# Four attention stages: context turned behind the values, statistics two slots on, entries' weights two slots sooner, zeros by DMA, queries normed ahead of sums

## The edit

- attn0: `turn_back` (TensorE) runs at the end of its slot, behind the transposes and values, instead of among the projections ahead of them; ScalarE copies the high part of a weight block one slot later.
- xattn0: `add_x` (VectorE) is parted: the statistics run two slots after the sum with x, and GpSimd's `norm` two slots later too.
- attn1: x is turned three slots earlier (`T_SLOT` 11 to 8), the entries' weights are projected two slots earlier (`W_SLOT` 12 to 10) and right behind the unit's projection; on VectorE their logits come at the end of the slot, and less-max, shares and sums in slots of their own. GpSimd's wait and clears in the last slots go.
- xattn1: the padded buffers are cleared by four DMAs from a new input of zeros (0.5 + 0.5 + 0.5 + 2 MB), issued when the last projections are out, ahead of the feed-forward weights; on VectorE `queries_in` and `queries_normed` come ahead of the row statistics and of the second sum.

```diff
@@ -347,8 +347,6 @@
                     v_half(b, 1)
-                if b and s == CW1:
-                    turn_back(b - 1, 1)
                 if b + 1 < B and s == TURN:
@@ -359,12 +357,17 @@
                     v_half(b + 1, 0)
-                if b < B and s == CW0:
-                    turn_back(b, 0)
                 if b + 1 < B and s == CHUNK1:
...
+            def behind(b, s):
+                if b and s == CW1:
+                    turn_back(b - 1, 1)
+                if b < B and s == CW0:
+                    turn_back(b, 0)
@@ -383,6 +386,7 @@
                     values(n - 3)
+                behind(n // NH, n % NH)
@@ -450,8 +454,8 @@
                 beside(n // NH, n % NH)
-                if n in SPLIT_SLOT:
-                    copy_high(SPLIT_SLOT.index(n))
+                if n - 1 in SPLIT_SLOT:
+                    copy_high(SPLIT_SLOT.index(n - 1))
@@ -1537,6 +1541,8 @@
+        def row_stats():
             norm_stats(nc, g, after, r, st, mv, NT, var_ready)
@@ -1571,7 +1577,10 @@
                     add_x(b - 1)
+                if b > 0 and n == Z + 2:
+                    row_stats()
         add_x(B - 1)
+        row_stats()
@@ -1625,7 +1634,7 @@
                     round_in(*e)
-                if b > 0 and n == Z + 1:
+                if b > 0 and n == Z + 3:
                     norm(b - 1)
@@ -1709,7 +1718,7 @@
-    T_SLOT, W_SLOT, E_SLOT, C_SLOT = 11, 12, 16, 20
+    T_SLOT, W_SLOT, E_SLOT, C_SLOT = 8, 10, 16, 20
     FIRST_UNITS = 6
@@ -1908,6 +1917,10 @@
                 project(bu, u)
+            if b is not None and b + 1 < B and n == W_SLOT:
+                pe.wait_ge(ring_out, place[b + 1, "t", 0] + 1)
+                pe.wait_ge(pj_out, b * NU + n + FIRST_UNITS)
+                entry_weights(b + 1)
             bm, m = pair_behind(slot, 6)
@@ -1916,10 +1929,6 @@
                 turn(e)
-            if b is not None and b + 1 < B and n == W_SLOT:
-                pe.wait_ge(ring_out, place[b + 1, "t", 0] + 1)
-                pe.wait_ge(pj_out, b * NU + n + FIRST_UNITS)
-                entry_weights(b + 1)
             if b is not None and b + 1 < B and n == E_SLOT:
@@ -2025,7 +2034,7 @@
                 heads(b, head_of(n))
-            if b is not None and b + 1 < B and n == W_SLOT:
+            if b is not None and b + 1 < B and n == W_SLOT + 2:
                 entry_exps(b + 1)
@@ -2103,6 +2112,8 @@
+        def entry_less_max():
             after(nc.vector.tensor_reduce(lmax, w4, AX_X, ALU.max))
@@ -2187,6 +2198,7 @@
         entry_logits(0)
+        entry_less_max()
         dve.wait_ge(g.d_bias_loaded[0], 16)
@@ -2219,8 +2231,6 @@
                 unit_normed(bu, u)
-            if coming and n == W_SLOT:
-                entry_logits(b + 1)
             bu, u = unit_behind(slot, 0)
@@ -2229,10 +2239,16 @@
+            if coming and n == W_SLOT:
+                entry_logits(b + 1)
             if coming and n == W_SLOT + 1:
+                entry_less_max()
+            if coming and n == W_SLOT + 2:
                 entry_shares(b + 1)
-            if coming and W_SLOT + 2 <= n < W_SLOT + 2 + HC:
-                entry_sums(b + 1, n - W_SLOT - 2)
+            if coming and W_SLOT + 4 <= n < W_SLOT + 4 + HC:
+                entry_sums(b + 1, n - W_SLOT - 4)
             if coming and n == E_SLOT + 1:
@@ -2331,11 +2347,7 @@
                 sparse_out(bm, m)
-            if slot == LAST - 3:
-                pool.wait_ge(ring_ps, place[B - 1, "u", LAST_TURNED] + 1)
-                pool.wait_ge(pj_ps, B * NU)
-            if slot - LAST in (-3, -2, -1, 0, 1):
+            if slot - LAST in (0, 1):
                 next(ahead)
@@ -2591,7 +2603,7 @@
         act.wait_ge(kt_ps, 1)
-        act.wait_ge(cleared, 1)
+        act.wait_ge(cleared, 16)
         for i in (0, 1):
@@ -2650,7 +2662,7 @@
             dve.wait_ge(v_ps, half + 1)
-            dve.wait_ge(v_cleared, 1)
+            dve.wait_ge(v_cleared, 16)
             for odd in range(2):
@@ -2705,14 +2719,14 @@
         dve.wait_ge(krq, 1)
-        dve.wait_ge(kp_cleared, 1)
+        dve.wait_ge(kp_cleared, 32)
         rms(kp, ks, krs, gk, kp_ready)
...
         dve.wait_ge(kt_ps, 1)
-        dve.wait_ge(cleared, 1)
+        dve.wait_ge(cleared, 16)
         for i in (2, 3):
@@ -2729,22 +2743,29 @@
                 queries_in(b + 1)
-            sums(b, 0)
+            if b:
+                row_stats()
+            else:
+                sums(b, 0)
             if b + 1 < B:
                 queries_meansq(b + 1)
+            if b:
+                sums(b, 0)
+            if b + 1 < B:
+                queries_normed(b + 1)
             sums(b, 1)
...
             nc.vector.reciprocal(rs, rs)
-            if b + 1 < B:
-                queries_normed(b + 1)
             nc.vector.drain()
...
         add_x(B - 1)
+        row_stats()
@@ -2756,15 +2777,7 @@
-        nc.gpsimd.memset(kp, 0.0)
-        nc.gpsimd.memset(qp, 0.0).then_inc(kp_cleared, 1)
-        yield
-        nc.gpsimd.memset(kT[:, 0:2], 0.0)
-        yield
-        nc.gpsimd.memset(kT[:, 2:4], 0.0).then_inc(cleared, 1)
-        yield
         root(kms, 1, krs, kssum, krq)
-        nc.gpsimd.memset(v, 0.0).then_inc(v_cleared, 1)
         yield
@@ -2780,7 +2793,14 @@
-    return Stage(tensor, scalar, vector, gpsimd), normed
+    def clear(sp, zeros):
+        sp.dma_start(kp.rearrange("p t n -> p (t n)"), zeros[:, 0:NT * NH * 32]).then_inc(kp_cleared, 16)
+        sp.dma_start(qp.rearrange("p t n -> p (t n)"), zeros[:, 0:NT * NH * 32]).then_inc(kp_cleared, 16)
+        sp.dma_start(v, zeros[:, 0:B * H]).then_inc(v_cleared, 16)
+        sp.dma_start(kT.rearrange("p c n -> p (c n)"), zeros[:, 0:NQ * B * 4 * SC]).then_inc(cleared, 16)
+    return Stage(tensor, scalar, vector, gpsimd), normed, clear
@@ -3016,16 +3036,20 @@
+        d_in = d
...
             d, used, d_rows, d_left = attn1(nc, g)
-            e, e_rows = xattn1(nc, g, d_rows, d_left)
+            e, e_rows, e_clear = xattn1(nc, g, d_rows, d_left)
             f, _, store = ffn(nc, g, "f_", 1, e_rows)
...
                     load_xattn1(sp)
-                    for signal, count in used:
+                    for signal, count in used[0:2]:
                         sp.wait_ge(signal, count)
+                    e_clear(sp, d_in["zeros"])
+                    sp.wait_ge(*used[2])
                     load_gates(sp, 1)
@@ -3134,6 +3158,7 @@
+    z["zeros"] = np.zeros((P, 4 * B * 4 * SC), np.float32)
     ct = i["ctx_2048"].reshape(B * SC, H).T
```

## The computation

```python
x = _layernorm(x + _L0_attn_ref(x, ...))    # 16 heads of 16, causal
x = _layernorm(x + _L0_xattn_ref(x, ctx_2048, ...))    # fp8-rounded inputs, self and cross core
x = _layernorm(x + _L0_ffn_ref(x, ...))    # 64 experts, top 6
x = _layernorm(x + _L1_attn_ref(x, ...))    # sparse entries + local window
x = _layernorm(x + _L1_xattn_ref(x, ctx_2048, ...))    # 16 heads of 16, 64 keys
x = _layernorm(x + _L1_ffn_ref(x, ...))    # 8 experts, top 2
...
def _L1_attn_ref(...):
    q = apply_rope(rmsnorm(q, qn_w), pos)
    w_log = (hidden_states @ Wcmp + bcmp).reshape(Bq, C, RATIO)
    w_cmp = jax.nn.softmax(w_log, axis=-1)
    entries = jnp.einsum('bcr,bcrh->bch', w_cmp, hidden_states.reshape(Bq, C, RATIO, HID))
    ck = apply_rope(rmsnorm(entries @ Wk + bk, kn_w), block_ends)
    cv = entries @ Wv + bv
    ...
    merged = (ctx_sparse + ctx_local) * 0.5
...
def _L1_xattn_ref(...):
    q = rms_norm(x @ Wq + bq, gq).reshape(b, -1, n, d)
    k_img = rms_norm(ctx_img @ Wk_img + bk_img, gk_img).reshape(b, -1, n, d)
    ...
    img_x = _attend(q, k_img, v_img)
    ...
    return out @ Wo + bo
```

## Where the time went without the edit

| what | before |
|---|---|
| median of 3 runs (lowest to highest) | 1715.15 us (1713.02 to 1718.06) |
| the profiled execution: its time / its span | 1715.92 us / 1714.1 us |
| TensorE / VectorE / ScalarE / GpSimd busy, share of the span | 91% / 62% / 45% / 45% |
| 0 to 215 us (attn0): TensorE busy / granted clock, share of full | 180.72 us / 0.97 |
| 270 to 700 us (most of xattn0) | 403.06 us / 1.00 |
| 760 to 900 us (ffn) | 135.51 us / 1.00 |
| 1024 to 1149 us (the second batch of attn1) | 113.45 us / 0.96 |
| 1398 to 1440 us (the tail of attn1) | 33.00 us / 0.92 |
| 1440 to 1530 us (most of xattn1) | 84.36 us / 0.87 |
| 1530 to 1714 us (ffn) | 177.21 us / 0.98 |

### One profiled run, no edit

The page is one execution under the profiler, slowest core; times in us unless marked ns, Lnnn a source line. Parts: engine busy times, 40 slices in busy tenths (PEclk is TensorE's granted clock), DMA queues, the critical chain, the costliest instruction groups (busy, mean ns, idle before and its releaser), DMA issues. The chain is left out here.

```text
span 1714.1 us, 23674 instructions
## 1 busy us (share of the span) xinstructions
PE 1552.1 (91%) x7370; PEld 1128.9 (66%) x7370; DVE 1057.9 (62%) x2782; ACT 774.9 (45%) x1900; POOL 776.3 (45%) x908
## 2 busy tenths in 40 slices
PE   7989769999999999999986889989989988999998
PEld 6888547877777777647463556656656667854646
DVE  4798447777777776633314777777767765653331
ACT  3565357878778777310102444444444444321010
POOL 4996245656656665201013656656746662210101
PEclk9999979999999999999998999999999999899999
DMA  8443383322322330610022000000000021000000
GB/s 307 173 177 153 122 362 123 123 99 99 123 108 78 136 123 24 237 61 1 1 88 62 1 1 1 1 1 1 1 1 1 1 112 50 1 1 1 13 1 13
DMA packets 37196, 127.68 MB, mean 74 GB/s; under 512 B 6128, under 2 KB 22768, under 8 KB 24400
## 3 DMA queue, kind: packets, MB, share of 16 engines
q1 hardware_dynamic: 37072, 126.17, 19.6%
HBM read 104.14 MB, written 22.02 MB: 74 GB/s over the span
## 5 line engine op out<-in xcount | busy, mean ns | idle before, releaser
L126 POOL TENSOR_TENSOR x_and_work<-x_and_work 128x512 f32<-128x512 f32 (+1 forms) x22 | 23.5, 1069 | 414.2 <-DVE x_and_work L118 413.7
L1788 PE MATMUL ps<-big,x_and_work 128*128 128x512 f32 x384 | 187.6, 613 | 2.4 <-DVE big L2126 2.4
L804 ACT ACTIVATE x_and_work<-ps 128x512 f32<-128x512 f32 (+1 forms) x68 | 40.6, 597 | 237.4 <-PE ps L699 237.4
L1813 PE MATMUL ps<-consts,x_and_work 128*128 128x128 f32 x532 | 87.7, 289 | 59.3 <-POOL x_and_work L1770 23.2
L1600 POOL TENSOR_TENSOR x_and_work<-x_and_work 128x512 f32<-128x512 bf16 x64 | 74.0, 1156 | 141.5 <-DVE x_and_work L1643 141.5
L920 DVE TENSOR_TENSOR x_and_work<-ps,x_and_work 128x512 f32<-128x512 f32 (+1 forms) x66 | 45.6, 691 | 138.7 <-PE ps L705 137.9
L699 PE MATMUL ps<-x_and_work,side 128*128 128x512 f32 (+1 forms) x272 | 130.2, 601 | 0.0
L1813 PEld LDWEIGHTS ps<-consts,x_and_work 128*128 128x128 f32 x532 | 62.9, 146 | 101.3 <-POOL x_and_work L1770 42.8
L1216 PE MATMUL ps<-ring,xq 128*128 128x512 f32 x384 | 117.9, 438 | 11.5 <-issue 6.8
L705 PE MATMUL ps<-x_and_work,side 128*128 128x512 f32 (+1 forms) x272 | 128.2, 594 | 0.0
L734 PE MATMUL ps<-big,x_and_work 128*128 128x256 f32 (+1 forms) x544 | 125.5, 388 | 0.0
(11 more groups left out here) (331 smaller groups left out, 4119.0 us busy)
## 6 DMA issues: line engine op xcount, KB each, us to landing
ring<-blocks SPq DMA_DIRECT2D x48, 1024.0 KB, 4.9
blocks<-ring SPq DMA_DIRECT2D x20, 1024.0 KB, 3.9
wproj<-blocks SPq DMA_DIRECT2D x8, 1024.0 KB, 12.5
side<-in_f_wg SPq DMA_DIRECT2D x2, 2112.0 KB, 8.9
side<-in_f_wu SPq DMA_DIRECT2D x2, 2112.0 KB, 12.3
big<-in_b_wproj SPq DMA_DIRECT2D x1, 4096.0 KB, 29.1
big<-in_f_wd SPq DMA_DIRECT2D x2, 2048.0 KB, 13.8
big<-in_b_wq SPq DMA_DIRECT2D x1, 2048.0 KB, 13.0
```

The costliest lines, as they stand in the source:

```text
L1788: last = nc.tensor.matmul(ps[:, PJ_BANK[u % 2], :], xT[:, b % 2, c, t * P:(t + 1) * P], wt[:, c, cols], start=c == 0, stop=c == HC - 1)
L1813: last = nc.tensor.transpose(ps[:, BANK[n % 2], a * P:(a + 1) * P], tile, ident)
```

## Forecast, written ahead of the run

Outside the feed-forward stages, the prediction took hand-overs between engines in fixed slots as the limit. Terms of -9, -6, -5 and -2 us sum to -22 us, less one for collisions: 1694 us, 8 times in 10 between 1681 and 1706.

## Timing with the edit

Faster: a run takes 1.1% less time than it did.

The changed kernel takes 1698.25 us (median; 1694.17 to 1701.91) against 1716.61 us (four runs, 1713.02 to 1719.21): a ratio of 0.9889, 95% interval 0.9867 to 0.9911, so 1.1% or some 19 us faster. Its profiled execution is the shortest of its four, 1694.17 us, with a span of 1692.0 us, 22.1 us shorter than that of before.

A forecast was written before the change was run, and what follows sets the result against it.

The forecast's parts named there:

- collisions: Whole kernel: 1 us taken off the forecast gain of 22 us for new collisions.
- the entries' weights: Sparse attention, three turns between batches: VectorE's 3.30 us waits go, two thirds of 9.9 us counted: -6 us.
- the first attention stage: First attention stage: ScalarE's 20.0 us and TensorE's 8.7 us of waits, a third of 28.7 counted: -9 us.
- cross attention: Cross attention: first round's 1.18 us wait for normed queries goes, later rounds lose most of the gain: -2 us.
- no more clears on GpSimd: Sparse attention's tail: zeros by DMA remove stretched VectorE operations and a 0.90 us clear on the chain: -5 us.
- late zeros: Rival: 3.5 MB of zeros land some 20 us late, padded keys wait: about 1728 us; slower by over 0.3%: 0.04.

## Afterwards

### Why the prediction was right

The forecast was 1694 us: four terms of 9, 6, 5 and 2 us, less one for collisions, off the time before. 1698.25 us were measured, 19 us (1.1%) faster. The direction and the size were right, but two of the four terms failed in their reason (the entries' weights and the first attention stage) and a third (cross attention) came by the clock; that the sum came out so near is in part luck. Where one term was too large others were too small, and a good part of the gain is TensorE's clock, which no term named: the granted clock (the share of full clock that the profile records, over the whole span) was 0.961 to 0.966 in the runs of the kernel before and 0.970 to 0.973 in those of the changed one. An estimate from the two profiled executions, span times the missing share (1714.1 us at 0.966, 1692.0 us at 0.973), puts up to 12.6 of their 22.1 us down to it.

**Main cause: no more clears on GpSimd.** With GpSimd's clears put back alone the kernel takes 1708.44 us and loses 10.6 of the 19 us (ratio to before 0.9951 in place of 0.9889, intervals apart). The mechanism was the forecast one: in the last slots of the sparse attention stage two operations of VectorE, one of them on 2 elements a partition, took 2.17 and 2.46 us, until the clears beside them ended, TensorE waited 3.86 us for them, and behind the wait ran eight matmuls in 3.74 us that take 1.99 us otherwise. The Trainium skill, "SBUF — State Buffer" under "Who interferes with whom", says that a tensor_scalar of VectorE can take the port pair that it shares with GpSimd, and that the one who comes second blocks for the other's whole instruction. The trace agrees in the blocking and shows more of it than one instruction: the operation of 2.17 us began while a GpSimd instruction ran, and ended 0.02 us behind the second of two clears that followed without a pause. The term was put at 5 us, as 4 us of stretched operations and 0.9 us of a clear on the chain. In the traces these last slots are 6.1 us shorter than before, and 8.1 us shorter than with the clears put back: the term left out the lower clock that goes with TensorE's wait (0.93 before, 0.89 with the clears put back, 1.00 in the changed kernel). The rival of the forecast, late zeros, did not come: 2 MB landed 10.2 us after their issue, and VectorE did not wait for them.

**The entries' weights, forecast 6 us: right in kind, too much in the stage, more in the end.** VectorE's three waits of 3.30 us for these weights between batches are gone, 9.9 us together, yet the middle of the sparse attention stage became only 4.1 us shorter, and with this part put back alone 2.6 us longer. The step that failed is that two thirds of the waits are time. The earlier slots made new waits: the three projections behind the entries' keys and values now wait 2.4 us each for VectorE to take those out of the buffer `ps`, 0.58 to 1.25 us before, and three others wait 0.45 to 1.58 us for the logits, so that TensorE waits 10.7 us there in place of 2.4; and behind the longest of them four matmuls take up to 3.44 us, against 1.99 us. By the time, this part is worth 8.6 us (1706.17 us with it put back, ratio 0.9939, intervals just apart), of which 4.6 us lie in the trace of the following stage, at a lower granted clock (0.85 against 0.91).

**The first attention stage, forecast 9 us: too much, and the time shows none of it.** Its reason was that ScalarE waited 20.0 us for VectorE's cuts and TensorE 8.7 us for the context, and that a third of both is time. ScalarE's share was none: its wait for the cut was only exchanged for one for the maxima behind it (40.9 to 63.1 us), and VectorE ends both. A wait that is taken from an engine which then waits for the same other engine is no time. TensorE's wait for the context fell from 8.7 to 0.7 us while its next one, ahead of the values, grew from 6.0 to 8.7 us; the 5.3 us that are left are what the stage became shorter in the trace, where TensorE was busy 156.4 us both times. Its idle time in the stage was 10.5 to 13.2 us in the four kernels with both steps and 14.4 to 15.8 us in the four with one or both of them as before. So the steps take some 1 to 5 us of it, but with both put back the kernel keeps its time (1699.74 us, ratio 0.9880, 0.9851 to 0.9910, against 0.9889). These intervals speak against 9 us; a price of some 5 us or less they can't tell from nothing. With one step put back the stage's waits were longer and its granted clock higher (1.00 against 0.98), so that its length moved by only 1.5 and 1.6 us; why the clock stayed up there is open.

**Cross attention, forecast 2 us: 5.1 us in the trace, of which the waits that the order shortens are 0.3.** TensorE's three waits for the normed queries fell from 4.86 to 4.57 us together; in the later rounds next to nothing was gained, as forecast. The other 4.8 us are TensorE's own busy time, 76.36 to 71.55 us over the same 412 matmuls: the granted clock was 0.91 in place of 0.85. In a kernel with the new order and only the entries' weights in their old slots, the stage took 81.5 us at 0.85, nearly as long as with the old order (82.0 us). So the stage's gain is shown to hang on the clock. Whether the order helped to keep the clock up is not shown: with the order put back alone the stage took 80.0 us at 0.87 and the kernel 1704.79 us, 4.5 us more, with intervals that overlap. The Trainium skill, "TensorE: Matmul & The Clock Gate" under "HAM oscillation — how this bites in real kernels", lays such falls to the engine's idle gaps. The trace agrees where matmuls run at nearly half their rate behind a wait of 3.86 us (3.74 us for what takes 1.99); but a wait of 1.68 us stands in one kernel with a fall behind it and in another without. What decides that was not isolated.

The parts put back one by one lose 10.6, 8.6, 4.5 (not proven) and about 0 us, nominally more than the 19 us together. That they share the clock of the stages behind them, so that their prices need not add, is an explanation that no run tested; the intervals alone leave room for the difference.

### What to carry to other kernels

Look for short VectorE operations that a trace shows many times as long as their fellows (here 2.17 us against 0.16): if a GpSimd operation ends where they end, move that work to a DMA or to a time when VectorE is not awaited, and count the slower matmuls behind TensorE's wait with it. Count a wait only on the engine that paces the stage; when moving steps to earlier slots, look up which step then waits in their old place. Compare stages between traces by busy time and granted clock before crediting a reordering, and give a stage's gain a price only by putting its part back. Where that price is near the spread of the times, compare the pacing engine's idle time in the stage, over several kernels.

### What was not expected of the hardware

The same wait of TensorE (1.68 us, same code around it) was followed by 16 matmuls in 1.87 us in one kernel and in 2.95 us in another, and a stage of 412 matmuls took 76.9 us in four of the eight kernels and 78.6 to 82.0 us in the others. And VectorE's cuts of 128x1024 in the first attention stage, 1.21 us each as a rule, took up to 4.56 us while GpSimd prepared weights. In three kernels whose stage is the same and began at 18.3 to 18.6 us ten of them took over 1.5 us, in a fourth, where it began at 19.9 us, thirteen.
